# Spread zero rows for empty neighbour slots, and fewer, longer transfers for the query and key stacks

## The chip, the cores and the metric

The kernel runs on one core of one Trainium2 chip. The metric is the device time of one execution in microseconds (us). The median of three timed runs of the kernel before is 2785.38 us (2782.84 to 2788.39).

## What is computed

Eight graphs of 1024 nodes with 128 features go through two layers. Each layer is a graph step and a mixture of experts, each added to its input after a layer norm. Cut to what matters here:

```python
# layer 0, graph step: each node takes its first 25 neighbours in order of number
scores = jnp.where(A != 0, -arange(N), -inf)
vals, idx = jax.lax.top_k(scores, 25)
feats = where(vals > -inf, X[idx], -inf)          # empty slots count as nothing
agg = feats.max(axis=2)
agg = where(degree <= 25, maximum(agg, 0.0), agg) # a node with few neighbours: at least 0
out = relu(concat([X, agg]) @ W + b)
# layer 0: 8 experts, the 2 best of each node.  layer 1, graph step:
scores = einsum('bhqd,bhkd->bhqk', q, k) / sqrt(16)   # 8 heads of 16
ctx = softmax(where(adj > 0, scores, -1e9)) @ v
# layer 1: 6 experts, the 2 best of each node
```

## The kernel before

Nodes lie in 8 tiles of 128 (one node per partition). The five engines each follow one list of named steps, `ORDERS`, written out by hand for each of 12 passes; `name.t` is step `name` for tile t. In a pass one graph is in its attention, the next in its experts' mixture and score maxima, the next but one in its neighbour search, so the "whole" passes hold work of several graphs. An engine takes its steps strictly in this order, and a step that waits holds back all that stands behind it. SP issues nearly all plain transfers, in one queue; POOL issues the indirect ones.

**Neighbour search.** For tile t, ACT and PE find a class of the largest degree (`deg.t`, `class.t`). DVE (`find.t`, line 935 on) multiplies the adjacency by `countdown` = 1024 - column, takes the 8, 16 or 25 largest values by class and turns them into row numbers, `slot_idx` = 1024 - value (line 953). An empty slot has the value 0 and so names row 1024 of `table`, a row of zeros behind the 1024 normed input rows. POOL (`gather.t`, `fetch` at line 818) then issues one indirect transfer per slot: 128 rows of 512 B, one into each partition of `G`. `G` has two halves, so `gather.t` waits for the reduction of tile t-2. DVE (`pmax.t`, lines 973 to 990) waits for all slots of the tile (a small memset at line 647 holds the wait) and takes their maximum. `store_x` (line 739) writes the normed rows of the next graph to `table` once the last reduction is done, and the next graph's `gather.0` waits for it.

In all there are 792 such transfers: 8 tiles of 25 slots, 18 of 16 and 38 of 8. The indirect transfers of the mixture (`scatter`, line 846, and `collect`, line 862; 16 of each per graph) move the same 128 rows of 512 B, every row another one.

**Stacks.** Queries and keys of a graph are split in three bf16 parts each (`split_parts`, lines 1178 to 1182). `sp.i` (line 757) stores the three parts of queries (i = 0) or keys (i = 1) to `parts_dram`; ACT may write the key parts (`qk.1`, line 1364) only when the queries' store has landed, as both use `parts`. `stack.g` (line 769) then loads, for 4 of the 8 heads, six pairs of parts into the 96 rows of `QS` and `KS` (in the last graph `W_sb` and `home`): 12 transfers, each of 16 rows and 4 pieces of 2 KB a row. PE's steps `s.t.h` (line 1590) multiply them, and DVE takes the maxima (line 1258). SP's next loads (`load_mask`, `load_adj`, `w1`, `xs`) stand behind the stack in its queue. `load_adj.1` also waits for the keys' store.

Of the kernel before, what the change touches and what calls it, by code (L numbers as in the profile page):

```python
# [28 lines left out]
SLOTS = 25  # L29
TOP = 32  # L30
ROUNDS = TOP // 8
ROWS = NODES + 1
E0, HID0 = 8, 512
HC = HID0 // P
E1, RH = 6, 64
# [1 line left out]
HEADS, D = 8, 16  # L37
PARTS = 3
PAIRS = 6
QPART = [0, 1, 0, 1, 2, 0]  # L40
KPART = [0, 0, 1, 1, 0, 2]
SROWS = PAIRS * D
GH = 4
BIG = float(2 ** 30)
# [182 lines left out]
def signals(step):  # L227

    k = step[0]
    H = lambda *key: [("H", key, 1)]  # L230
    Y = lambda *key: [("Y", key, 1)]
    A = lambda *key: [("A", key, 1)]
    if k == "lnv":
        return [("var", step, 1)]
    if k == "sq":
        return [("sq", step, 1)]
    if k == "ln":
        return [("xn0" if step[1] == 0 else "xn", step, 1)]
    if k == "gT":
        return sum([H("xn", hf) + H("agg", hf) for hf in range(2)], [])  # L240
    if k == "gnn":
        return H("gnn", 0) + H("gnn", 1)
    if k == "gnn_add":
        return [("x1", step, 1)]
    if k == "load_res":
        return [("resx", step, 16)]
    if k == "load_x":
        return [("xin", step, 16)]
    if k == "again":
        return [("xrow", step, 16)]  # L250
    if k == "store_x":
        return [("tab", step, 16)]
    if k == "load_adj":
        return [(f"adj{int(step[1] in ASIDE)}", step, 16)]
    if k == "load_mask":
        return [("adjm", step, 16)]
    if k == "mask":
        return [("adjmf", step, 1)]
    if k == "find":
        return [("adjf", step, 1), ("idx", step, 1)]  # L260
    if k == "deg":
        return [("dg", step, 1)]
    if k == "class":
        return H(*step) + [("cat", step, 1)]
    if k == "pmax":
        return [(f"gat{step[1] % 2}", step, 16 * SLOTS), ("aggr", step, 1)]
    if k == "qT":
        return H("ta", 0) + H("ta", 1) + H("tq", 0) + H("tq", 1)
    if k == "qk":
        i = step[1]  # L270
        return H("qk", i, 0) + H("qk", i, 1) + [("q1", ("q1", i, 0), 1), ("q1", ("q1", i, 1), 1)]
    if k == "sp":
        return [("parts", step, 1), ("pd", step, 16)]
    if k == "stack":
        return [(f"stack{step[1]}", step, 16 * 2 * PAIRS)]
    if k == "v":
        return H("v", 0) + H("v", 1)
    if k == "t0":
        return H("t0", 0) + H("t0", 1)
    if k in ("t1", "r1"):  # L280
        return H(*step) if len(step) > 1 else H(k, 0) + H(k, 1)
    if k in ("lg0", "lg1"):
        return H(*step)
    if k in ("sm", "cha"):
        return [("dl", step, 1)]
    if k in ("smx", "ex"):
        return [("ed", step, 1)]
    if k == "chb":
        return [("wts", step, 1)]
    if k == "wt":  # L290
        return H("wT", *step[1:])
    if k == "b":
        return [("H", ("b", step[1], hf), 1) for hf in (step[2:] or range(2))]
    if k == "rank":
        return A("rank") + [("mk", ("cha", 0), 1)]
    if k == "dest":
        return [("bk", step, 1)]
    if k == "xs":
        return [(f"xl{step[1] % 2}", step, 16)] + ([("sca", ("scatter",), 16 * 2 * TILES)] if step[1] == 0 else [])
    if k == "w1":  # L300
        return [(f"w1{step[1] % HOMES}", step, 16)]
    if k in ("xT", "up"):
        return H(*step)
    if k == "dn":
        return Y("yb", step[1] // HTILES) if step[1] % HTILES == 0 else []
    if k == "ys":
        return [(f"yst{step[1] % 2}", step, 16)]
    if k == "mix":
        return [(f"col{step[1]}", step, 16 * TILES)]
    if k == "s":  # L310
        return A(*step)
    if k == "mparts":
        return [("mp", step, 1)]
    if k == "mT":
        return A("mT")
    if k == "mc":
        return [("ms", step, 16 * PARTS)]
    if k == "st":
        return A(*step, 0) + A(*step, 1)
    if k == "av":  # L320
        return Y("av", step[1], step[2]) if step[3] == 0 else []
    if k == "finb":
        return H("ctx", step[1], step[2])
    if k == "projt":
        return H("ctxT", step[1])
    if k == "projm":
        return H("proj", step[1])
    if k in ("u1", "u2"):
        return H(*step)
    if k == "y1":  # L330
        return Y(*step)
    if k == "store":
        return [("out", step, 16)]
    return []
# [39 lines left out]
def graph_kernel(nc, x, adj, gW, gb, Wg, bg, W1, b1, W2, b2, Wq, Wk, Wv, Wo, bo,  # L374
                 rw1, rb1, rw2, rb2, ew1, eb1, ew2, eb2, ew3, eb3, out):
    ctx = ExitStack()
    with ctx:
# [3 lines left out]
        def sem(name):  # L381
            return ctx.enter_context(nc.semaphore(name))
# [1 line left out]
        table = nc.dram_tensor("table", (ROWS, C), F32, kind="Internal").ap()  # L384
        xs_dram = nc.dram_tensor("xs_dram", (SORTED, C), F32, kind="Internal").ap()
        ys_dram = nc.dram_tensor("ys_dram", (SORTED, C), F32, kind="Internal").ap()
        parts_dram = nc.dram_tensor("parts_dram", (2, PARTS, P, NODES), BF16, kind="Internal").ap()


        gW_sb = sb("gW_sb", [P, 2, C])  # L390
# [71 lines left out]
        WT = sb("WT", [2 * TILES * EP, P])  # L462
        tmp = sb("tmp", [P, HALF])
        bias_rows = tmp[:, 0:P]
        zrows = tmp[0:1, P:2 * P]
        HB = sb("HB", [P, 2, HC, HALF])

        adjm = sb("adjm", [P, NODES], I32)
# [43 lines left out]
        s_w = sem("weights_loaded")  # L512
        s_const = sem("constants_made")
        s_zero = sem("sorted_rows_zeroed")
        s_zrow = sem("zero_row_stored")
        s_ident = sem("identity_zeroed")
        s_made = sem("vector_constants_made")
        s_btp = sem("bias_transposed")
# [118 lines left out]
        x_v = x.rearrange("b (t p) c -> b p t c", p=P)  # L637
        adj_v = adj.rearrange("b (t p) m -> b t p m", p=P)
        out_v = out.rearrange("b (t p) c -> b p t c", p=P)
        parts_v = parts_dram.rearrange("s k (h d) n -> s k d h n", d=D)  # L640
        half = [slice(0, HALF), slice(HALF, NODES)]
        htiles = [slice(0, HTILES), slice(HTILES, TILES)]
        block = ctx.enter_context(nc.Block())
# [28 lines left out]
            late_loads.append((bias_diag[t * EP:t * EP + E0, t % HTILES, :], b2))  # L672
            late_loads.append((bias_diag[(TILES + t) * EP:(TILES + t) * EP + E1, t % HTILES, :], eb3))
        N_LOADS = 16 * (len(loads) + len(late_loads))
        N_CONST = 8

        @block.sync
        def _(sp):
            def body(ps, b, step):
                kind = step[0]  # L680
                if kind == "load_x":
# [3 lines left out]
                    if b == -4:  # L685
                        for t in range(2):
                            sp.dma_start(adjacency[t], adj_v[0, t, :, :]).then_inc(S[f"adj{int(t in ASIDE)}"], 16)
                        sp.wait_ge(s_const, N_CONST)
                        sp.dma_start(table[NODES:ROWS, :], zrows).then_inc(s_zrow, 16)
                elif kind == "again":  # L690
                    stored = at(ps, "tab")
                    if ps.near:
# [57 lines left out]
                elif kind == "load_mask":  # L750
                    t = step[1]
                    sp.wait_ge(*at(ps, "adjmf", ("mask", t - 1) if t >= 1 else None))
                    sp.dma_start(adjm[:, :], adj_v[b + 1, t, :, :]).then_inc(S["adjm"], 16)
                elif kind == "sp":
                    i = step[1]
                    sp.wait_ge(*at(ps, "parts", step))
                    sp.dma_start(parts_dram[i, :, :, :].rearrange("k p n -> p k n"),
                                 parts[:, :, :]).then_inc(S["pd"], 16)
                elif kind == "stack":
                    g = step[1]  # L760
                    stored = at(ps, "pd", ("sp", 1))
                    if ps.att and not ps.apart:
                        seen = is_taken(ps, ("st", 1, g, TILES - 1, 1))
                        sp.wait_ge(*seen)
                    sp.wait_ge(*stored)
                    mine = slice(g * GH, (g + 1) * GH)
                    for i, (stack, which) in enumerate(zip(stacks_of(b + 1), (QPART, KPART))):
                        for j, k in enumerate(which):
                            sp.dma_start(stack[D * j:D * j + D, mine, :],
                                         parts_v[i, k, :, mine, :]).then_inc(S[f"stack{g}"], 16)  # L770
                elif kind == "mc":
                    sp.wait_ge(*is_taken(ps, ("mT",)))
                    for k in range(PARTS):
                        sp.dma_start(stacks_of(b + 1)[0][SROWS + k:SROWS + k + 1, :, :].rearrange("o h n -> o (h n)"),
                                     mT[0:HEADS * TILES, k, :]).then_inc(S["ms"], 16)
                elif kind == "store":
                    sp.wait_ge(*is_taken(ps, ("y1", N1 - 1)))
                    sp.dma_start(out_v[b, :, :, :], residual_of(b)[:, :, :]).then_inc(S["out"], 16)
# [7 lines left out]
        def _(pool):  # L786
# [3 lines left out]
            pool.memset(before[:, :], 1.0).then_inc(s_ident, 1)  # L790
            pool.memset(tmp[:, 0:2 * P], 0.0).then_inc(s_const, 1)
            pool.memset(bias_diag[:, :, :], 0.0).then_inc(s_const, 1)
            pool.iota(countdown[:, :], pattern=[[-1, NODES]], base=NODES, channel_multiplier=0,
                      allow_small_or_imprecise_dtypes=True).then_inc(s_const, 1)
            pool.iota(eidx[:, :, :], pattern=[[0, TILES], [1, EP]], base=0, channel_multiplier=0,
                      allow_small_or_imprecise_dtypes=True).then_inc(s_const, 1)
# [86 lines left out]
        def _(dve):  # L883
# [48 lines left out]
            def find(ps, t, b):  # L932
# [13 lines left out]
                with dve.If(which > 0):  # L946
                    settle(dve.match_replace(score[:, :], tp[:, 0:few], score[:, :], 0.0))
                    settle(dve.max(tp[:, few:some], score[:, :]))
                    with dve.If(which > 1):
                        for r in range(some // 8, ROUNDS):  # L950
                            settle(dve.match_replace(score[:, :], tp[:, 8 * r - 8:8 * r], score[:, :], 0.0))
                            settle(dve.max(tp[:, 8 * r:8 * r + 8], score[:, :]))
                dve.tensor_scalar(slot_idx[:, t, :], tp[:, 0:SLOTS], -1.0, float(NODES),
                                  ALU.mult, ALU.add).then_inc(S["idx"], 1)

                dve.tensor_scalar(kept(b + 3)[:, t:t + 1], tp[:, 0:1], 0.0, None, ALU.is_gt)
# [756 lines left out]
```

## Time and profile before

| | |
|---|---|
| median of three runs | 2785.38 us |
| the profiled execution | 2763.13 us, of it span 2761.3 us |
| PE busy | 2057.2 us (75%) |
| DVE busy | 1787.0 us (65%) |
| ACT busy | 1230.9 us (45%) |
| POOL busy | 1111.4 us (40%), 817.9 of it in the 792 neighbour transfers |
| DMA engines' time, hardware queue (SP) | 26.1% of 16 engines |
| DMA engines' time, software queue (POOL) | 23.7% of 16 engines |

The span is that of the first to the last instruction of one profiled execution; its time is 22 us under the median of the timed runs. Stages differ: until about 410 us the program searches and runs a mixture with no attention beside it; from 680 to 2140 us lie the five whole passes of 290 us; after 2140 us no search is left.

### The profile page before, as it was taken

What the parts mean: (1) busy time and instruction counts of PE and PEld (TensorE: products, weight loads), DVE (VectorE), ACT (ScalarE), POOL (GpSimd) and SP (SyncE); (2) the same over time, 40 slices, a digit from 0 to 9 for tenths busy, and PEclk for the clock granted to TensorE, in tenths of its full rate; (3) what the DMA queues carried; (4) which work ended last, traced back from release to release, by engine and by line L of the source; (5) the groups of instructions that cost most, each with busy time, mean ns of one, the idle gap of its engine ahead of it and who ended that gap; (6) DMA issues with size and microseconds to landing.
All of it is one profiled execution on the core that took longest, in us unless ns stands there. A gap on an engine that the chain in (4) does not pass through costs nothing.

```text
span 2761.3 us, 45517 instructions
## 1 busy us (share of the span) xinstructions
PE 2057.2 (75%) x14226; PEld 1249.6 (45%) x14226; DVE 1787.0 (65%) x5212; ACT 1230.9 (45%) x2299; POOL 1111.4 (40%) x1207
## 2 busy tenths in 40 slices
PE   0013332687878898888888887888798989996898
PEld 0013331364546544664365544654465556441454
DVE  3455255787668866886688677885787367628614
ACT  1103211244744574546454664356355644651364
POOL 5757654754653266425552466146532200200000
PEclk9996765688889997999899997999899999996999
DMA  3766956772866267635673468527651243131000
GB/s 74 118 125 115 120 103 128 130 160 81 130 132 142 57 130 136 134 89 97 120 152 107 94 122 127 129 81 113 137 128 55 67 110 92 55 61 36 17 2 8
DMA packets 203352, 277.10 MB, mean 100 GB/s; under 512 B 30255, under 2 KB 126924, under 8 KB 203084
## 3 DMA queue, kind: packets, MB, share of 16 engines
q1 hardware_dynamic: 169548, 205.17, 26.1%
q0 software_dynamic: 33536, 68.75, 23.7%
q8 instruction: 120, 1.97, 0.3%
q14 instruction: 148, 1.21, 0.2%
HBM read 229.89 MB, written 43.52 MB: 99 GB/s over the span
## 4 chain that ended last, share of the span: by engine, by line
PE 35%; DVE 30%; issue 17%; POOL 7%; ACT 5%; DVEq 3%; DMA 3%; POOLq 1%; ACTq 0%; SPq 0%
DVE tmp L1258 14%; PE PY L1626 7%; PE PA L1612 7%; PE PA L1615 6%; POOL G L818 6%; PE PY L1684 2%; ACT HB L1414 2%; PE PA L1590 2%; PE PH L1676 2%; PE PY L1578 2%; PE PH L1568 2%; DVE G L973 2%; DMA parts<-in_adj 1%; DVE residual L1166 1%; DVE score L941 1%
## 5 line engine op out<-in xcount | busy, mean ns | idle before, releaser
L818 POOL DMA_INDIRECT G<-table,slot_idx x792 | 817.9, 1033 | 267.7 <-issue 265.3
L1414 ACT ACTIVATE HB<-PA 128x1024 f32<-128x1024 f32 x512 | 497.8, 1020 | 248.3 <-PE PA L1615 247.7
L1258 DVE CUSTOM_DVE_ANT_0 tmp<-PA,mask 128x1024 bf16<-128x1024 f32 x448 | 548.4, 1224 | 85.8 <-issue 85.8
L651 POOL TENSOR_TENSOR pool_pad<-pool_pad 1x1 f32<-1x1 f32 x143 | 31.3, 227 | 909.8 <-DVE dve_pad L990 351.1
L1612 PE MATMUL PA<-QS,KS 99*128 99x512 bf16 x896 | 355.5, 397 | 38.6 <-ACT HB L1414 22.5
L1590 PE MATMUL PA<-KS,QS 96*128 96x512 bf16 x896 | 287.9, 424 | 123.2 <-DVE MX L1258 115.8
L1615 PE MATMUL PA<-identb,mask 128*128 128x128 bf16 x3584 | 359.3, 224 | 0.0
L1615 PEld LDWEIGHTS PA<-identb,mask 128*128 128x128 bf16 x3584 | 286.8, 100 | 118.6 <-issue 16.5
L1394 ACT ACTIVATE home<-PH,mparts 128x128 f32<-128x128 f32 x736 | 209.1, 369 | 254.2 <-PE PH L1568 254.1
L1626 PE MATMUL PY<-HB,VS 128*32 128x512 f32 x2048 | 282.2, 626 | 0.5 <-ACT HB L1414 0.5
L1568 PE MATMUL PH<-XT,home 128*128 128x128 f32 x1472 | 223.8, 302 | 47.7 <-ACT XT L1387 25.3
L1568 PEld LDWEIGHTS PH<-XT,home 128*128 128x128 f32 x1472 | 205.2, 214 | 75.9 <-issue 37.7
L1437 ACT ACTIVATE parts<-PH,bias_T 128x512 f32<-128x512 f32 x192 | 131.7, 686 | 237.8 <-PE PH L1676 175.2
L647 DVE MEMSET dve_pad<- 1x1 f32 x668 | 39.3, 59 | 288.4 <-DMA G<-table,slot_idx 181.0
L1578 PE MATMUL PY<-W_sb,home 128*128 x1472 | 206.0, 286 | 10.7 <-ACT home L1394 8.7
L1578 PEld LDWEIGHTS PY<-W_sb,home 128*128 128x128 f32 x1472 | 196.0, 203 | 24.4 <-issue 16.7
L1590 PEld LDWEIGHTS PA<-KS,QS 96*128 96x128 bf16 x896 | 75.2, 103 | 276.7 <-DVE MX L1258 208.2
L1612 PEld LDWEIGHTS PA<-QS,KS 99*128 99x128 bf16 x896 | 89.0, 99 | 186.8 <-ACT HB L1414 140.5
L846 POOL DMA_INDIRECT xs_dram<-xn,dest x128 | 130.9, 1023 | 40.3 <-issue 40.3
L862 POOL DMA_INDIRECT G<-ys_dram,dest x128 | 127.8, 999 | 40.1 <-issue 40.1
L1684 PEld LDWEIGHTS PY<-ew_sb,parts 128*128 128x128 f32 x768 | 98.3, 196 | 84.2 <-ACT parts L1437 55.7
L1467 PE MATMUL PH<-excess,ones 128*1 128x2 f32 x128 | 12.2, 165 | 165.1 <-ACT excess L1333 158.8
(205 smaller groups left out, 2964.2 us busy)
## 6 DMA issues: line engine op xcount, KB each, us to landing
home<-in_L_ffn_W SPq DMA_DIRECT2D x184, 256.0 KB, 5.2
adjm<-in_adj SPq DMA_DIRECT2D x64, 512.0 KB
adj_sb<-in_adj SPq DMA_DIRECT2D x40, 512.0 KB
G<-table,slot_idx POOLq DMA_INDIRECT x792
parts<-in_adj SPq DMA_DIRECT2D x24, 512.0 KB, 6.7
home<-xs_dram SPq DMA_DIRECT2D x48, 256.0 KB, 6.0
ys_dram<-HB SPq DMA_DIRECT2D x48, 256.0 KB, 4.3
parts_dram<-parts SPq DMA_DIRECT2D x16, 768.0 KB
```

The source lines that it names most:

```text
L818: pool.indirect_dma_start(G[:, t % 2, s, :], None, table, bass.IndirectOffsetOnAxis(slot_idx[:, t, s:s + 1], axis=0), bounds_check=ROWS - ...
L1258: ins = dve.tensor_tensor_reduce(out=junk, in0=psum(ps, step)[:, :], in1=mask_of(b + 1)[:, t, :], scale=1.0, scalar=LOWEST, op0=ALU.add, o ...
L1394: ins = act.activation(hid[j % HIDDEN][:, c * P:(c + 1) * P], psum(ps, step)[:, c * P:(c + 1) * P], ACT.Gelu, bias=bias_of[:, k, n:n + 1])
L1414: act.activation(HB[:, kc % 2, 2 * pr:2 * pr + 2, :], psum(ps, key)[:, :].rearrange("p (h q) -> p h q", h=2), ACT.Exp, scale=float(D) ** - ...
L1437: act.activation(HE[:, k, :], psum(ps, step)[:, :], ACT.Relu, bias=bias_T[:, col + e:col + e + 1]).then_inc(*emptied(ps, step))
L1568: ins = pe.matmul(psum(ps, step)[:, c * P:(c + 1) * P], W1_home[:, j % HOMES, c * P:(c + 1) * P], rows, start=True, stop=True)
L1578: ins = pe.matmul(psum(ps, ("yb", q))[:, r * C:(r + 1) * C], hid[j % HIDDEN][:, c * P:(c + 1) * P], W2_sb[:, expert[j], c, :], start=(c == ...
L1590: ins = pe.matmul(psum(ps, step)[:, half[hf]], queries[0:SROWS, h, t * P:(t + 1) * P], keys[0:SROWS, h, half[hf]], start=True, stop=True)
L1612: pe.matmul(o, keys[0:SROWS + PARTS, h, kc * P:(kc + 1) * P], queries[0:SROWS + PARTS, h, half[qh]], start=True, stop=False)
L1615: ins = pe.matmul(o[:, qt * P:(qt + 1) * P], mask_of(b)[:, qh * HTILES + qt, kc * P:(kc + 1) * P], identb[:, :], start=False, stop=(qt == ...
L1626: ins = pe.matmul(psum(ps, key)[32 * hh:32 * hh + 32, :], VS[:, kc, (D + 1) * (g * GH + hh):(D + 1) * (g * GH + hh) + 32], HB[:, kc % 2, h ...
L1684: ins = pe.matmul(psum(ps, step)[:, tt * C:(tt + 1) * C], HE[:, 2, tt * P:(tt + 1) * P], ew_sb[:, 2, e, :], start=True, stop=True)
```

## The change

Two things change, both in what transfers touch.

1. The table has 1024 rows of zeros behind its 1024 rows instead of one. `countdown` becomes 1024 + 8p - column for partition p, and a new column `pad_row` = 1024 + 8p stands where 1024 stood, so a filled slot names the same row as before and an empty slot of partition p names row 1024 + 8p, 4 KB from its neighbour's. The zero rows are stored once, at the start, by one transfer of 512 KB in place of 512 B. POOL makes `pad_row` with one more `iota`; the instruction at line 953 takes its second operand from a column instead of a constant.
2. `parts_dram` is laid out part, d, head, node instead of part, head, d, node. So the four heads of a stack lie in one piece of 8 KB per row. The store becomes three transfers (one per part) with the same 2 KB pieces. A stack is 6 transfers: of the queries parts 0 to 2, 0 to 1 and 0 (48, 32 and 16 rows), of the keys part 0 three times, part 1 twice and part 2 once; the repeats come by a source dimension of step 0. The order of the six pairs changes, their set does not.

```diff
-ROWS = NODES + 1
+APART = 8
+ROWS = NODES + P * APART
-QPART = [0, 1, 0, 1, 2, 0]
-KPART = [0, 0, 1, 1, 0, 2]
+RUNS = [(0, 3), (3, 2), (5, 1)]
-        parts_dram = nc.dram_tensor("parts_dram", (2, PARTS, P, NODES), BF16, kind="Internal").ap()
+        parts_dram = nc.dram_tensor("parts_dram", (2, PARTS, D, HEADS, NODES), BF16, kind="Internal").ap()
-        zrows = tmp[0:1, P:2 * P]
+        zrows = tmp[:, P:2 * P]
+        pad_row = sb("pad_row", [P, 1])
...
-                        sp.dma_start(table[NODES:ROWS, :], zrows).then_inc(s_zrow, 16)
+                        sp.dma_start(table[NODES:ROWS, :].rearrange("(p r) c -> p r c", r=APART),
+                                     zrows.unsqueeze(1).to_broadcast([P, APART, C])).then_inc(s_zrow, 16)
...
-                    sp.dma_start(parts_dram[i, :, :, :].rearrange("k p n -> p k n"),
-                                 parts[:, :, :]).then_inc(S["pd"], 16)
+                    for k in range(PARTS):
+                        sp.dma_start(parts_dram[i, k, :, :, :].rearrange("d h n -> h d n"),
+                                     parts[:, k, :]).then_inc(S["pd"], 16)
...
-                    for i, (stack, which) in enumerate(zip(stacks_of(b + 1), (QPART, KPART))):
-                        for j, k in enumerate(which):
-                            sp.dma_start(stack[D * j:D * j + D, mine, :],
-                                         parts_v[i, k, :, mine, :]).then_inc(S[f"stack{g}"], 16)
+                    queries, keys = stacks_of(b + 1)
+                    for part, (first, n) in enumerate(RUNS):
+                        rows = slice(D * first, D * (first + n))
+                        sp.dma_start(queries[rows, mine, :].rearrange("r h n -> r (h n)"),
+                                     parts_dram[0, 0:n, :, mine, :].rearrange("k d h n -> (k d) (h n)")).then_inc(S[f"stack{g}"], 16)
+                        sp.dma_start(keys[rows, mine, :].rearrange("r h n -> r (h n)"),
+                                     parts_dram[1, part:part + 1, :, mine, :].rearrange("k d h n -> k d (h n)").to_broadcast(
+                                         [n, D, GH * NODES])).then_inc(S[f"stack{g}"], 16)
...
-            pool.iota(countdown[:, :], pattern=[[-1, NODES]], base=NODES, channel_multiplier=0,
+            pool.iota(countdown[:, :], pattern=[[-1, NODES]], base=NODES, channel_multiplier=APART,
+                      allow_small_or_imprecise_dtypes=True).then_inc(s_const, 1)
+            pool.iota(pad_row[:, :], pattern=[[0, 1]], base=NODES, channel_multiplier=APART,
...
-                dve.tensor_scalar(slot_idx[:, t, :], tp[:, 0:SLOTS], -1.0, float(NODES),
+                dve.tensor_scalar(slot_idx[:, t, :], tp[:, 0:SLOTS], -1.0, pad_row[:, 0:1],
```

SP's queue at the first stack loads, before; a row gives line, destination and source, and the destination's extents:

```order
L757 DMA parts_dram<-parts 128x3x1024 x2
L749 DMA parts<-in_adj 128x1024
L769 DMA QS<-parts_dram 16x4x1024 x6
L769 DMA KS<-parts_dram 16x4x1024 x6
L769 DMA QS<-parts_dram 16x4x1024 x6
```

And the same place now, from the two stores to the first `load_adj` behind the stacks:

```order
L759 DMA parts_dram<-parts 8x16x1024 x6
L750 DMA parts<-in_adj 128x1024
L772 DMA QS<-parts_dram 48x4096
L774 DMA KS<-parts_dram 48x1x4096
L772 DMA QS<-parts_dram 32x4096
L774 DMA KS<-parts_dram 32x1x4096
L772 DMA QS<-parts_dram 16x4096
L774 DMA KS<-parts_dram 16x4096
```

No step moves past another: each store is three transfers with an outer extent of 8 in place of one with 128, and each stack is three pairs of transfers, queries and keys in turn, where six of queries stood ahead of six of keys. In the built program the sources of the first two key transfers have the extents 3x16x4096 and 2x16x4096, the first with step 0.

## Rows read from the trace of the kernel before

**Rows 1.** The page: span, the software queue's total, the chain by engine, the gathers.

```profile
span 2761.3 us, 45517 instructions
...
q0 software_dynamic: 33536, 68.75, 23.7%
...
PE 35%; DVE 30%; issue 17%; POOL 7%; ACT 5%; DVEq 3%; DMA 3%; POOLq 1%; ACTq 0%; SPq 0%
...
L818 POOL DMA_INDIRECT G<-table,slot_idx x792 | 817.9, 1033 | 267.7 <-issue 265.3
...
G<-ys_dram,dest POOLq DMA_INDIRECT x128, 2.6
```

**Rows 2.** Busy time in the whole passes: length, PE, PEld, DVE, ACT, POOL, clock, DMA.

```profile
680.00:2140.00 1460.00, 1259.44 (x8866) 770.86 (x8863) 1087.66 (x3198) 773.63 (x1435) 686.38 (x739) 0.92 0.57 115
```

**Rows 3.** DMA by queue in 29:40, 50:62, 225:247: packets, MB, share of 16 engines.

```profile
q0 software_dynamic: 256, 0.52, 17.5%
...
q0 software_dynamic: 264, 0.57, 66.5%
...
q0 software_dynamic: 480, 0.98, 13.5%
```

**Rows 4.** Waits of DVE for gathers: whole span, 410:680, 680:2100 (total, times, longest).

```profile
DVE dve_pad L647 <- DMA G<-table,slot_idx: 181.0, 20, 32.3
...
DVE dve_pad L647 <- DMA G<-table,slot_idx: 18.6, 2, 17.0
...
DVE dve_pad L647 <- DMA G<-table,slot_idx: 31.4, 6, 6.9
```

**Rows 5.** Timelines (start, us, engine) of POOL, DVE, SP over the first graph's search.

```profile
27.66 1.58 POOL L818 DMA_INDIRECT G<-table,slot_idx  x1 [1.44 <-issue]
...
166.83 0.99 POOL L818 DMA_INDIRECT G<-table,slot_idx  x1 [0.30 <-issue]
...
176.12 0.06 DVE L647 MEMSET dve_pad<- 1x1 f32 x1 [3.32 <-DMA G<-table,slot_idx]
...
178.11 0.06 DVE L990 MEMSET dve_pad<- 1x1 f32 x1 [0.28 <-issue]
...
180.86 0.40 SPq L739 DMA_DIRECT2D table<-XT  x1
```

**Rows 6.** Timelines of POOL, DVE and ACT in the second graph's search.

```profile
334.30 0.18 POOL L651 TENSOR_TENSOR pool_pad<-pool_pad 1x1 f32<-1x1 f32 x1 [12.02 <-DVE dve_pad L990]
...
368.37 1.00 POOL L818 DMA_INDIRECT G<-table,slot_idx  x1 [0.30 <-issue]
...
375.38 0.06 DVE L647 MEMSET dve_pad<- 1x1 f32 x1 [9.70 <-DMA G<-table,slot_idx]
...
330.90 0.60 ACT L1404 ACTIVATE HB<-PY 128x512 f32<-128x512 f32 x1 [32.06 <-DMA ys_dram<-HB]
```

**Rows 7.** A whole pass: timelines of DVE and PE, and PE's windows (length, busy, clock).

```profile
1062.56 0.06 DVE L647 MEMSET dve_pad<- 1x1 f32 x1 [6.66 <-DMA G<-table,slot_idx]
...
1067.58 0.61 PE L1612 MATMUL PA<-QS,KS 99*128 99x512 bf16 x1 [4.07 <-DVE MX L1258]
...
1080.00:1090.00 10.00, 7.46 (x16) 0.53 0.38 109
```

**Rows 8.** Store and stack: DMA in 2415.8:2419.4, 2419:2435.5, 0:13; timelines of ACT, SP, PE.

```profile
q1 hardware_dynamic: 400, 0.79, 58.4%
...
q1 hardware_dynamic: 960, 1.57, 74.1%
...
DMA packets 1330, 1.57 MB, mean 121 GB/s; under 512 B 49, under 2 KB 1074, under 8 KB 1330
...
972.83 1.08 ACT L1364 ACTIVATE parts<-PH 128x512 bf16<-128x512 f32 x2 [2.24 <-DMA parts_dram<-parts]
...
1035.87 2.67 SPq L769 DMA_DIRECT2D QS<-parts_dram  x6
...
1062.47 1.04 PE L1590 MATMUL PA<-KS,QS 96*128 96x512 bf16 x4
```

More of the change, by code:

```diff
@@ L272, in signals @@
     if k == "sp":
-        return [("parts", step, 1), ("pd", step, 16)]
+        return [("parts", step, 1), ("pd", step, 16 * PARTS)]
     if k == "stack":
-        return [(f"stack{step[1]}", step, 16 * 2 * PAIRS)]
+        return [(f"stack{step[1]}", step, 16 * 2 * len(RUNS))]
     if k == "v":
@@ L514, in graph_kernel @@
         s_zero = sem("sorted_rows_zeroed")
-        s_zrow = sem("zero_row_stored")
+        s_zrow = sem("zero_rows_stored")
         s_ident = sem("identity_zeroed")
@@ L639, in graph_kernel @@
         out_v = out.rearrange("b (t p) c -> b p t c", p=P)
-        parts_v = parts_dram.rearrange("s k (h d) n -> s k d h n", d=D)
         half = [slice(0, HALF), slice(HALF, NODES)]
@@ L674, in graph_kernel @@
         N_LOADS = 16 * (len(loads) + len(late_loads))
-        N_CONST = 8
+        N_CONST = 9
         @block.sync
```

## The prediction

> **What bounds the kernel now.** I read the page first: the chain that ended last lies on PE for 35%, DVE 30%, the issue of instructions 17%, POOL 7% [rows 1]. No engine is the bound throughout, so the second view is busy time by stage. In the five whole passes PE is busy 1259 of 1460 us at a clock of 0.92 [rows 2]: there PE sets the end, and what idles it costs time. The third view is the waits. DVE waits 181.0 us for `G` in 20 places, of which 18.6 us lie in 410:680 and 31.4 us in the whole passes [rows 4]; so 131.0 us lie before 410 us, where no attention covers them. The fourth view is the DMA by queue.
>
> The last shows what is wrong with the gathers. A gather moves 64 KB, on each of 16 engines one piece of 4 KB (8 rows of 512 B), and half of the queue's packets carry data. In 29:40, early slots, 128 pieces took 17.5% of 16 x 11 us, 241 ns each; in 225:247, where only scatters run and every row differs, 198 ns; in 50:62, late slots, 66.5% of 192 us over 132 pieces, 967 ns [rows 3]. The amount is the same in each; what grows from early to late slots is the number of empty ones, which all read row 1024. Over the span 23.7% of 16 x 2761.3 us is 10,471 us in 16,768 pieces [rows 1]; taking 4,096 mixture pieces at 0.2 us off leaves 9,650 us for 12,672 gather pieces, 760 ns on average. POOL issues a gather every 1.3 us (1.00 and 0.30 of idle, [rows 6]), so slots at about 1 us and more queue up, and the tile's last slot lands long after its issue.
>
> **Part 1, zero rows apart.** I assume that a row which only one partition reads costs what distinct rows cost, 0.20 to 0.24 us, and that a tile's last slot then lands 2.6 us after its issue, as `collect` does [rows 1].
>
> First graph, until the table is stored again: the last slot is issued at 166.83 and DVE has it at 176.12, 9.3 us later [rows 5]. At 2.6 and some 0.4 for the semaphore, 6.3 go. The reduction is done at 178.11, the store is issued at 180.86 [rows 5]: SP's own queued loads are late by 2.7, and the same slow pieces hold them; these go too (between 0 and 2.7). From 27.66 to 167.82 POOL issues 97 gathers, which at 1.3 us are 126.1 of 140.2; eight tiles' pads and waits fill the other 14.1, and 0.75 a tile, 6.1 in all, I leave for pads. 8.0 go: these are waits that end with a late tile. Together 17.0, between 9 and 17.
>
> Second graph, to 378: `gather.5` waits 12.02 us for `pmax.3` [rows 6]; 12.2 with its pad. `gather.6` waits some 1.5. The last slot is issued at 368.37 and had at 375.38, 7.0 us later; 3.0 is left, so 4.0 go [rows 6]. Together 17.7. The 32.06 us that ACT waits for a store of `ys_dram` [rows 6] end in the same stretch (the store shares the engines with slow pieces), and go with them; I count nothing more for it.
>
> Third graph, 410:680: one wait of 17.0 us of two [rows 4]. PE and DVE have other work there, so of it I take 8, between 3 and 15.
>
> Whole passes: six waits, 31.4 us. In the one at 1062.56 DVE waits 6.66 us and PE in turn 4.07 for DVE's maxima [rows 7]. By that share, 0.61, the six cost 19.2. The bounds are 10 (half is lost to the next wait, POOL's or ACT's) and 41: all of 31.4, and 3 us at each of three places for the clock, since PE's 7.46 us in 1080:1090 ran at 0.53 [rows 7] and would be 4.3 at 0.92.
>
> The new instructions: the 512 KB store at the start stands in SP's queue behind the first adjacency loads, and POOL's first gather needs indices some 20 us later; nothing of it shows. Line 953's column operand is on DVE in 64 places. No row shows what it adds; from above it is the 0.06 us of a whole 1x1 instruction [rows 5], 3.8 in all, from below 0, and I take 1, as a tile's `find` is seldom what POOL waits for.
>
> **Part 2, the store.** In 2415.8:2419.4 lies the last graph's store of 768 KB with nothing beside it: 400 packets are 384 pieces of 2 KB and 16 completions, and 58.4% of 3.6 us [rows 8] is 2.1 us of moving on each engine, 48 KB at 23 KB/us. Now each of the three transfers has an outer extent of 8. In 0:13 the page's count of packets under 512 B is 49 [rows 8], which is 3 x 16 completions of whole transfers and 1 for the one-row store of the zero row: a transfer uses as many engines as its outer extent. So the store has 8 engines, 96 KB each, and +2.1 us; at best it stays (0), at worst the other 1.5 us of the window double too (3.6). `qk.1` on ACT waits for it, 2.24 us at 972.83 [rows 8]: ACT is already there when it lands. Of eight such waits I read five where the landing comes within 1 us of ACT's copy; one full and four half delays are 6, at most 5 x 2.1 = 10.5. SP's two more issues, 0.45 us each as 2.67 for six shows [rows 8], lie inside the first transfer's move.
>
> **Part 2, the stacks.** Before: 768 pieces of 2 KB; in 2419:2435.5 they and their 192 completions took 74.1% of 264 us [rows 8], so each engine moves its 96 KB in 12.2 us. SP's issue falls from 12 x 0.45 = 5.3 us to 2.7, and the queue behind it (`load_mask`, `load_adj`) moves up by 2.7. The queries now go in 48, 32 and 16 rows, all engines. The key transfers have outer extents of 3, 2 and 16: by the same reading of extents, engine 0 gets 24 + 128 + 16 + 128 + 8 + 8 = 312 KB. An engine's pace is 23 KB/us in the store and 96 KB / 12.2 = 7.9 in the stacks now, where 16 rows take each transfer. At 23 the keys take 13.6 us, at 7.9 39.5, against 12.2 now. I take 23: what is slow now is a piece of 2 KB into the same few rows, and the new pieces fill a whole row each. Were the queries' share slow beside them, or two slow engines alternate, 23 us (13.6 KB/us, about the middle) is the worse bound of the forecast; beyond it the slower rival begins. In the pass of rows 8 the stack is issued at 1035.87 and first used at 1062.47: 26.6 us, where it needs about 16.5, so 10.1 are to spare [rows 8]. About five of 16 stacks have 5 or less. Of those the 1.4 us show, less what the earlier issue gives back: 2 in all. From above, 10.8 - 2.7 - 5 = 3.1 for each, 15 in all; from below -5 (the queue behind moves up).
>
> Here the Trainium skill speaks against the change: "DMA: Bandwidth & Descriptors", section "Rules for kernel authors", says that a leading zero-stride broadcast of c copies keeps the whole transfer on at most c engines. The trace agrees in the one-row store, with its 49th small packet [rows 8]. What the engines' pace then makes of it is the slower rival below; taken without it (keys over 16 engines at 23 KB/us, about 4 us) the sum would be better by the 2 us.
>
> **Sum.** 17.0 + 17.7 + 8 + 19.2 = 61.9 gained; 6 + 2 + 1 = 9 lost; net 53. Against the profiled execution, 2763.1, that is 2710; the median of the runs lies 22.3 us higher, and I apply the same difference to it: 2785.4 - 53 = **2732**.
>
> **The rivals.** *The late stages gain nothing.* In the whole passes a DVE that waits no more for `G` may wait for POOL's issue or PE be busy anyway (1259 of 1460). Then 42.7 - 9 = 34 are left: 2752. For it: PE waits only 4.07 of 6.66. Against it: PE's wait is by name on DVE's maxima behind `G`.
>
> *Rows apart don't help.* The spread rows could still meet in one place of the memory, or the late slots be slow for another reason than the shared row. Then only the costs stay: 2785 + 9 = 2794. Against it: the table's own filled rows lie over 512 KB too, as the zero rows now do, and took 241 ns in the same kind of transfer [rows 3].
>
> *Keys on few engines (slower).* If an engine moves no faster than it did in the stacks before, 96 KB in 12.2 us, 7.9 KB/us, 312 KB take 39.5 us, 27 more; less 10.1 to spare, 17 late for each of 16 stacks, 272 in all: 2785 - 55 + 272 = 3002. PE would wait at line 1590 for the stack. It decides where 16 x late exceeds 55: 3.4 us beyond the 10.1, a stack of 12.2 + 13.5 = 25.7 us, 12.1 KB/us and engine. Against it: the store's pieces went at 23.
>
> **How the numbers follow.** Forecast 0.69; late stages gain nothing 0.13; rows don't help 0.07; keys late 0.11. About 0.2%, 5.6 us, is what a measurement of this kernel can tell from no change. The range takes the forecast's bounds: gains 61.9 up to 62 + 7 + 22 = 91 and costs 4 at the best, 2785 - 87 = 2698; gains down to 9 + 13.7 (without the landing at the end) + 3 + 10 = 36 and costs of 10.5 + 15 + 4 at the worst, 2779, which all at once is unlikely: 2773. It includes the first rival and leaves out the other two, 0.18: **2695 to 2773**. Faster 0.69 + 0.13 and a little less, 0.82; slower by over 0.2% 0.14 (the last two, less what lands near zero); same 0.04.
>
> **What would show it.** The software queue's share falls from 23.7% to about 9% (12,672 x 0.235 + 4,096 x 0.2 us of 44,180), with no stretch of late slots over 0.3 us a piece; DVE's waits for `G` fall from 181 to under 90, the rest being the issue pace of 1.3 us; `gather.5` no longer waits 12 us and ACT no longer 32 for `ys_dram`; the second search ends 35 us sooner. The store moves for 4.2 us rather than 2.1, and ACT's wait at line 1364 grows by 2. A stack is 15 to 17 us from its first issue to landing. It would be wrong if pieces of late slots stay near 1 us, if PE waits for stacks at line 1590, if key pieces crowd on three engines for over 25 us, or if PE's idle in the whole passes comes back under another name.

## The result, and the profile after

The changed kernel takes 2740.07 us (median of 4 runs, 2734.76 to 2742.22) where the kernel before takes 2786.61 in the same job: a ratio of 0.984, interval 0.982 to 0.986, 46.5 us less. The forecast was 2732, the range 2695 to 2773. A later job ran both again, 2736.64 against 2761.68 (ratio 0.991, 0.990 to 0.993). The changed kernel had moved by 3 us and the kernel before by 25, so the gain is 46.5 us in one job and 25.0 in the other; more on that below.

The page after, in its parts that answer to [rows 1]: span, the software queue's total, the chain by engine, the gathers.

```profile
span 2738.5 us, 45454 instructions
...
q0 software_dynamic: 33536, 68.75, 9.3%
...
DVE 30%; PE 26%; issue 19%; POOL 12%; DMA 4%; ACT 4%; DVEq 4%; POOLq 1%; SPq 1%; ACTq 0%
...
L826 POOL DMA_INDIRECT G<-table,slot_idx x792 | 819.4, 1035 | 263.4 <-issue 260.1
```

The same bytes in the same packets now take 9.3% of the engines' time in place of 23.7%. In 50:62, the late slots of [rows 3]:

```profile
q0 software_dynamic: 297, 0.59, 17.8%
```

That is 17.8% of 192 us over some 144 pieces, 237 ns each, where it was some 920: the 0.57 MB that [rows 3] show for the kernel before are 139 pieces of 4 KB, not the 132 that the prediction divided by to get 967. The gathers were repaired as forecast. But PE's share of the chain fell from 35 to 26%, and the waits point to the reason. First PE's (line 1598 was 1590), then DVE's and ACT's (lines 1186 and 1372 were 1178 and 1364); columns are total, times, longest:

```profile
PE PA L1598 <- DMA KS<-parts_dram: 23.3, 4, 11.5
...
PE PA L1598 <- DMA home<-parts_dram: 10.3, 2, 8.1
```

```profile
DVE dve_pad L647 <- DMA G<-table,slot_idx: 133.2, 18, 29.3
...
DVE tmp L1186 <- ACT parts L1372: 75.4, 11, 9.7
```

```profile
ACT parts L1372 <- DMA parts_dram<-parts: 38.5, 7, 11.1
```

In the kernel before, over the whole span:

```profile
DVE tmp L1178 <- ACT parts L1364: 40.9, 8, 8.3
...
ACT parts L1364 <- DMA parts_dram<-parts: 11.3, 3, 6.9
...
PE PA L1590 <- DMA KS<-parts_dram: 2.7, 1, 2.7
```

PE now waits 33.6 us for stacks, by name, only 5.2 of it in the whole passes (650:2060). ACT waits 38.5 us for the store of the query parts, and DVE 75.4 for ACT's copies behind it, where it was 2.7, 11.3 and 40.9. Not all of DVE's rise belongs to the store: with the zero rows alone DVE waits 51.1 us there, ACT 8.2, and PE not at all for stacks.

A table by stage: the issue by SP of the store of the next graph's rows to the table, or of a graph's output. The first column is the time in the kernel before, the others the difference to it in the changed kernel and in three experiments.

| place | before | changed | zero rows alone | stacks on 16 engines | stores and stacks on 16 |
|---|---|---|---|---|---|
| table stored, end of the first search | 180.86 | -17.5 | -17.6 | -16.8 | -15.4 |
| end of the second search | 382.86 | -30.2 | -31.7 | -32.7 | -30.9 |
| end of the third | 641.13 | -39.5 | -37.5 | -47.5 | -38.5 |
| output of graph 0 | 937.98 | -34.5 | -40.2 | -44.0 | -42.3 |
| output of graph 2 | 1517.26 | -33.2 | -56.4 | -45.8 | -60.9 |
| output of graph 4 | 2113.74 | -40.6 | -76.7 | -59.4 | -85.0 |
| output of graph 6 | 2608.61 | -19.8 | -76.6 | -59.1 | -85.0 |
| output of graph 7 | 2757.67 | -22.8 | -76.6 | -62.1 | -84.9 |

The changed kernel has its whole gain by 641 us. The whole passes bring 1 us more, and after 2114 it gives 18 us back. With the zero rows alone the five whole passes gain 39 us more, and nothing is lost behind them. Each column is one profiled execution, and three of the kernel before differ by up to 6 us at a place. The profiles of the later job, each against that job's own, have the same pattern with other sizes: the changed kernel gains 41 us by 641, 11 in the whole passes, and gives 29 back; with the zero rows alone the whole passes gain 52.

### The profile page after: what moved, and what is told of

The parts are those of the page before. It is cut to its first block, busy times and chain, and to the rows that moved or that the text cites. A ratio compares the mean times of both kernels' runs of the same rounds, so it can differ in the third digit from the quotient of the medians.

```text
span 2738.5 us, 45454 instructions
## 1 busy us (share of the span) xinstructions
PE 2055.6 (75%) x14226; PEld 1243.9 (45%) x14226; DVE 1791.3 (65%) x5212; ACT 1231.3 (45%) x2299; POOL 1113.6 (41%) x1208
## 4 chain that ended last, share of the span: by engine, by line
DVE 30%; PE 26%; issue 19%; POOL 12%; DMA 4%; ACT 4%; DVEq 4%; POOLq 1%; SPq 1%; ACTq 0%
DVE tmp L1266 14%; POOL G L826 10%; PE PY L1634 4%; PE PA L1620 4%; PE PA L1623 4%; PE PY L1692 2%; PE PA L1598 2%; ACT HB L1422 2%; DVE G L981 2%; PE PY L1586 2%; PE PH L1684 1%; DVE residual L1174 1%; PE PH L1576 1%; DMA home<-parts_dram 1%; DMA parts_dram<-parts 1%
## 5 line engine op out<-in xcount | busy, mean ns | idle before, releaser
L1623 PEld LDWEIGHTS PA<-identb,mask 128*128 128x128 bf16 x3584 | 290.3, 101 | 121.6 <-issue 21.9
L1576 PE MATMUL PH<-XT,home 128*128 128x128 f32 x1472 | 219.4, 298 | 12.7 <-ACT XT L1395 4.5
L1586 PEld LDWEIGHTS PY<-W_sb,home 128*128 128x128 f32 x1472 | 192.4, 200 | 17.4 <-issue 9.6
L647 DVE MEMSET dve_pad<- 1x1 f32 x668 | 39.2, 59 | 219.9 <-DMA G<-table,slot_idx 133.2
L1174 DVE SCALAR_TENSOR_TENSOR residual<-PY,wts,residual 128x128 f32<-128x128 f32 x384 | 108.1, 344 | 35.2 <-PE PY L1692 28.7
```

Source lines behind the costliest of these rows:

```text
L1174: ins = dve.scalar_tensor_tensor(out=res_f[:, t, :], in0=psum(ps, key)[:, tt * C:(tt + 1) * C], scalar=wts[1][:, TILES + t, e:e + 1], in1= ...
L1576: ins = pe.matmul(psum(ps, step)[:, c * P:(c + 1) * P], W1_home[:, j % HOMES, c * P:(c + 1) * P], rows, start=True, stop=True)
L1586: ins = pe.matmul(psum(ps, ("yb", q))[:, r * C:(r + 1) * C], hid[j % HIDDEN][:, c * P:(c + 1) * P], W2_sb[:, expert[j], c, :], start=(c == ...
L1623: ins = pe.matmul(o[:, qt * P:(qt + 1) * P], mask_of(b)[:, qh * HTILES + qt, kc * P:(kc + 1) * P], identb[:, :], start=False, stop=(qt == ...
```

## The experiments

**The zero rows alone.** The kernel before with part 1 of the diff and no more.

> The kernel before with only the zero rows apart; store and stacks as before. Theory 1 (all of the gain is the gathers', and the new store and stacks give part of it back): the changed kernel's 33.6 us of PE waiting for stacks go away, so about 2710 us, between 2700 and 2722; the software queue's share is 9 to 10%. Rival (the waits for stacks only took the place of other waits, part 2 is free): 2740, within 6. Rival (part 2 brought a share of the gain): 2750 or more.

Measured: 2684.22 us (2679.38 to 2686.53) against 2781.77, ratio 0.965 (0.963 to 0.966). It is 56 us faster than the changed kernel, more than any of the expectations. Run again beside the changed kernel on one chip, it took 2681.94 against 2736.64:

> The zero rows alone again, on the same chip as the changed kernel: 2684 within 5, so that the new store and stacks cost 56 us on one chip, between 50 and 62.

> The changed kernel again, beside the next two on the same chip: 2740 within 6 if it, like the other kernels with zero rows apart, does not follow the difference in before (2740 and 2786 together in the first job). If it follows before, it moves with it by up to 20.

So the new store and stacks cost 54.7 us there and 55.9 between the first two jobs. Neither kernel follows the kernel before in its change from job to job. Its waits of DVE for gathers in the whole passes (650:2033, to be held against 31.4 in [rows 4]):

```profile
DVE dve_pad L649 <- DMA G<-table,slot_idx: 3.3, 1, 3.3
```

And its chain, in which PE has its share back:

```profile
PE 36%; DVE 31%; issue 15%; POOL 8%; ACT 5%; DVEq 3%; POOLq 1%; DMA 0%; ACTq 0%
```

**The new store and stacks alone**, with one zero row (part 1 undone, of which one line):

```diff
-ROWS = NODES + P * APART
+ROWS = NODES + 1
```

> The changed kernel with the one zero row put back; new store and stacks alone. Theory 1: slower than before by 15 to 35 us, 2800 to 2820, since a stack lands about 9 us later and the stores 4 us later (with the slow gathers some of it hides beside other waits). Rival, part 2 is free: 2787 within 6. Rival, part 2 helps: under 2780.

Measured: 2843.67 us, ratio 1.022 (1.020 to 1.024), 62 slower. PE's waits (this kernel's line 1593):

```profile
PE PA L1593 <- DMA KS<-parts_dram: 64.5, 10, 12.7
...
PE PA L1593 <- DMA home<-parts_dram: 9.5, 2, 6.7
```

In 12 places PE waits 74.0 us for stacks. The sign is as expected and the size about twice that (62 where 15 to 35 were expected): the cost of part 2 is at least as large without part 1 as with it, so little of it hides beside slow gathers.

**Keys on 16 engines.** The rows of a stack are put in the order d, part. PE sums over them, so any order does, if queries and keys have the same. The 6 transfers and their 8 KB pieces stay; the sources' extents are now 16x3x4096, 16x2x4096 and 16x4096. The lines are cut to the source patterns:

```diff
-    parts_dram[0, 0:n, :, mine, :].rearrange("k d h n -> (k d) (h n)")
+    parts_dram[0, 0:n, :, mine, :].rearrange("k d h n -> d k (h n)")
...
-    parts_dram[1, part:part + 1, :, mine, :].rearrange("k d h n -> k d (h n)").to_broadcast([n, D, GH * NODES])
+    parts_dram[1, part:part + 1, :, mine, :].rearrange("k d h n -> d k (h n)").to_broadcast([D, n, GH * NODES])
```

> The changed kernel with the stacks' rows in the order d, part in place of part, d: the same 6 transfers of 8 KB pieces, but every source has an outer extent of 16. If the keys on 3 and 2 engines are what makes a stack late: it lands within 16 us of its first issue (20 to 28 in the changed kernel), PE waits under 12 us for stacks (33.6), and the time is 2740 - 20 = 2720, between 2710 and 2730. If it is the long pieces or the few rows of a transfer that are slow, the landing stays at 20 us or more and the time at 2740 within 6.

Measured: 2698.7 us (2689.65 to 2700.88), 41 less than the changed kernel, twice what was expected. PE waits for stacks 2.8 us in two places (2.0 and 0.8). The last graph's first stack is the clearest place, since nothing else is moved beside it. In the changed kernel (2397.0:2416.7; the first row is the engines' busy share in 40 slices, in tenths):

```profile
DMA  0091999989990202111121121202111111000000
...
q1 hardware_dynamic: 261, 1.57, 36.0%
```

and its two parts, 2397:2404.4 and 2404.4:2416.7:

```profile
q1 hardware_dynamic: 172, 0.96, 71.9%
...
q1 hardware_dynamic: 89, 0.61, 14.5%
```

With the keys on 16 engines (2367.5:2379.9):

```profile
DMA  0000799099979969799379595959594730000000
...
q1 hardware_dynamic: 288, 1.57, 73.0%
```

In the changed kernel all engines work for some 6 us, and then two or three go on alone for 12: 14.5% of 16 engines is 2.3 of them. The packets name it too: 261 less 192 pieces are 69 completions (small packets, one from each engine in use at a transfer's end), 3 x 16 of the queries and 16 + 3 + 2 of the keys. Each of the few runs fast enough once it is alone: 0.61 MB in 14.5% of 16 x 12.3 us, 21 KB/us. But while all work, an engine moves only 11 KB/us (0.96 MB in 71.9% of 16 x 7.4 us), and with the keys on 16 engines it stays so to the end (1.57 MB in 73.0% of 16 x 12.4 us). With 16 engines the same 1.57 MB are there 12.3 us after the first issue, in the changed kernel after 19.6, in the kernel before after 14.2.

PE shows the end of the same wait, in the last two graphs of the changed kernel:

```profile
2179.60 1.03 PE L1598 MATMUL PA<-KS,QS 96*128 96x512 bf16 x2 [6.59 <-DMA KS<-parts_dram]
...
2416.69 1.04 PE L1598 MATMUL PA<-home,W_sb 96*128 96x512 bf16 x2 [8.13 <-DMA home<-parts_dram]
```

**The store on 16 engines too.** The columns of the query and key weights are turned once, so that the 128 rows of `parts` come in the order d, head and one transfer with an outer extent of 128 stores them (waits, semaphores and the copy of the weights to `XB` are cut here):

```diff
-    for k in range(PARTS):
-        sp.dma_start(parts_dram[i, k, :, :, :].rearrange("d h n -> h d n"), parts[:, k, :])
+    sp.dma_start(parts_dram[i, :, :, :, :].rearrange("k d h n -> (d h) k n"), parts[:, :, :])
...
+    for i in range(2):
+        act.activation(Wat_sb[:, i, :].rearrange("c (d h) -> c d h", d=D),
+                       XB[:, P * i:P * i + P].rearrange("c (h d) -> c d h", d=D), ACT.Copy)
```

> As the run before, and the columns of the query and key weights are turned once so that the 128 rows of parts come in the order d, head: the store is one transfer again with an outer extent of 128. If the store's 8 engines cost time too: it lands 3.6 us after its issue again (7 to 9 in the changed kernel), and the time falls by another 4 to 15 us, to 2705 to 2716, at or under that of the zero rows alone. If the store's lateness is hidden: the same time as the run before within 5.

Measured: 2681.38 us (2678.19 to 2684.81), another 17.3 less where 4 to 15 were expected, and 2.8 under the zero rows alone (the runs overlap). So 8 KB pieces and half as many transfers are worth nothing that these runs can tell where all engines carry them: a stack lands 12.5 to 15 us after its first issue in most places, 13 to 16 before. The store of the changed kernel (2389.9:2397.1, the last graph's; [rows 8] has its equal at 58.4% of 3.6 us):

```profile
q1 hardware_dynamic: 408, 0.79, 37.1%
```

24 of the packets are completions, 3 x 8. 37.1% of 16 x 7.2 us is 42.7 us, 5.3 on each of 8 engines where it was 2.1. Its landing comes 7 to 9.7 us after the first issue in all 16 stores, 3.5 to 5.4 before, 3.5 to 4.7 here. ACT waits for it in the third graph, in the changed kernel:

```profile
942.87 1.09 ACT L1372 ACTIVATE parts<-PH 128x512 bf16<-128x512 f32 x2 [5.16 <-DMA parts_dram<-parts]
```

and with the wide store the first of the same two copies waits for PE instead:

```profile
930.88 0.60 ACT L1383 ACTIVATE parts<-PH 128x512 bf16<-128x512 f32 x1 [1.00 <-PE PH L1526]
```

**The store alone on 16 engines**, keys on 3 and 2 as in the changed kernel:

> The changed kernel with only the store of parts on all engines again (128 rows outermost); the keys still come over 3 and 2 engines. If store and keys delay the same chain one after the other, their costs add: 2740 - 17 = 2723, between 2715 and 2730, and PE still waits 25 us or more for stacks. If the late stacks hide the late stores: 2740 within 6.

Measured: 2712.8 us (2710.83 to 2714.62), just under the 2715 to 2730 expected. It is 23.8 less than the changed kernel in a job where before took the same 2762, and still 31 above store and stacks on 16. PE's waits for stacks fall to 14.5 us:

```profile
PE PA L1609 <- DMA KS<-parts_dram: 11.0, 6, 4.4
...
PE PA L1609 <- DMA home<-parts_dram: 3.5, 2, 2.3
```

Expected were 25 or more. The two costs, 31 for the keys with a wide store and 17 for the store with wide keys, add to 48; together they make 59 (2740.07 - 2681.38). The two are late one behind the other, as the pass of [rows 8] shows: from the issue of the queries' store to the stack's first issue are 66.7 us before and 73.4 in the changed kernel; from there to the stack's landing 15.1 and 23.8. The stack's 11.5 us of room shrink to 1.2, for both. That the 11 us beyond the sum come from room spent twice is argued from this pass, not shown. By the places of the table, the five whole passes gain 1 us in the changed kernel, 12 with the keys wide, 22 with the store wide and 47 with both (the store-wide kernel, which is no column there, by its own profile); behind them the changed kernel loses 18 us, the one with the store wide 8, and the two with the keys wide nothing. So the larger part of both costs lies in the whole passes, and behind them only the kernels with narrow keys lose.

**What of the zero rows matters.** 512 B apart instead of 4 KB (`APART = 1`), and only four rows, each read by 32 partitions:

> The zero rows alone, but 512 B apart instead of 4 KB (128 rows in 64 KB). If it matters only that partitions do not share a row: the same as with 4 KB, 2684 within 6, with late slots at 0.2 to 0.3 us a piece. If rows close together still meet in one place of the memory: late slots over 0.5 us a piece and 2700 to 2770.

> The zero rows alone, but only four of them, 128 KB apart, each read by 32 partitions. If a shared row serves its readers one after the other, a piece of a late slot takes a quarter of what the single row made of it, about 0.3 us, which is under the 1.3 us between two issues: the time is 2684 within 8. If any sharing is slow, late slots stay at 0.9 us or more and the time is 2740 or more.

Measured: 2680.07 us (2678.17 to 2682.43) packed, 2689.87 (2683.7 to 2691.58) with four. The software queue in 50:62, packed, then with four rows:

```profile
q0 software_dynamic: 288, 0.59, 17.2%
```

```profile
q0 software_dynamic: 288, 0.59, 24.4%
```

The distance is of no account here. Four rows cost 325 ns a piece, one row cost some 920, 128 rows 229. Of the 9.8 us between the two, 4.7 lie ahead of the first gather (32.53 in place of 27.79), where the making of four values keeps POOL; the rest I leave open, as the two profiled executions differ by 1.8 us only.

**The best of them.** Stores and stacks on 16 engines with the rows packed:

> Store and stacks on 16 engines, and the zero rows 512 B apart: what the experiments point to. Either part gave 3 to 4 us at most, inside what the intervals tell: 2678 within 5, the same as the zero rows alone or up to 7 us less. If long pieces or packed rows are worth anything of their own, it lies under 2676.

Measured: 2678.3 us (2667.78 to 2682.4), ratio 0.970 (0.967 to 0.972) in a job where the zero rows alone took 2681.94. As expected it is not to be told from them.

**The kernel before, twice more.**

> The kernel before, unchanged, profiled once more. The zero rows alone made 97 us by the runs but 77 between the two profiled executions, 62 by the prediction. If the first profiled execution of before was a short one by chance, this one has a span of 2775 to 2785, and the 15 to 22 us more lie in some of the whole passes (641 to 2114 in the first profile), as longer waits for G or a lower clock there. If profiling itself shortens it, the span is 2761 within 5.

> The kernel before once more. Its times in three jobs were 2786, 2782 and 2763 us, and both profiled executions (2763 and 2762) belong to the fast kind. If this job runs it near 2782, the profile shows where those 20 us lie: expected are longer pieces of the late slots (software queue's time up by some 5% from 654 us in the first profile) and the loss in the whole passes. If it is near 2763 again, its profile agrees with the first within 5 and the cause stays open.

Measured: 2761.67 and 2762.24 us, spans of 2759.9 and 2760.4, in jobs where the median of before was 2763 and 2762. Along the table's places they are within 4 and within 6 us of the first profile. In the first two jobs before took 2786 and 2782. So the first profile was no short one by chance: before has two levels some 20 us apart by job. The three later jobs ran on three chips, so chip and job can't be told apart. No profile of the kernel before at the longer level was had. The kernel with one zero row and the new stacks ran in a job with the longer time, and in its 50:62, where no store or stack runs yet, stand

```profile
q0 software_dynamic: 255, 0.53, 71.6%
```

129 pieces of 1.06 us, where the three profiles of before have 0.92 to 0.96. So late slots were longer there. But its second search, which ends ahead of the first store, ends only 5.0 us later than before's in the table; where the rest of the 20 us lies stays open.

## Why the forecast came out, step by step

The time lies in the range, 8 us above the forecast, and the mechanism of part 1 was right. That the number came so near is luck, in two ways.

First, two errors of opposite sign: part 1 gained 97.6 us (2781.77 - 2684.22) by the job's runs, 79.7 in the later job and 76.6 in the profiles, where the sum had 61.9; part 2 cost 54 to 62, where the sum had 8. By the profiles they don't cancel: the sum made 2710 of the profiled 2763.1, and the changed kernel's profiled execution is 2740.18, a net gain of 23 us and not 53.

Second, the step that added 22.3 us because the runs of the kernel before lay that far above its profile. It took this difference to hold for the changed kernel too, and it does not: the changed kernel's profiled execution and its median are the same (2740.18 and 2740.07). This hid most of the 30 us that the sum was off; in the later job, where before takes 2762, the gain is 25.0. One of the prediction's own signs of being wrong also came: PE waits for stacks, 33.6 us.

- **The shared row.** Right. Late slots fell from some 920 to 237 ns a piece and the queue's share to 9.3%, against about 9 forecast. The rival "rows apart don't help" is out.
- **First graph, 17.0.** Measured 17.5 (15.1 with the zero rows alone in the later job).
- **Second graph, 17.7.** The changed kernel gained 12.7 there, with the zero rows alone 14.1. `gather.5` no longer waits and ACT's 32 us for `ys_dram` are gone, but the term was 4 to 5 too high; which of its pieces, the rows don't tell.
- **Third graph, 8.** 9.3 in the changed kernel, 5.7 with the zero rows alone.
- **Whole passes, 19.2.** Without part 2 they gain 39.2. The five passes by PE's busy time and clock (length, busy, clock, DMA share; one pass and the sum), before and with the zero rows alone:

```profile
1227.17:1517.26 290.09, 253.31 (x1778) 0.92 0.58 117
...
sum 1472.61, PE 1266.81; mean PE 253.36
```

```profile
1181.40:1460.84 279.44, 244.71 (x1778) 0.96 0.45 121
...
sum 1433.38, PE 1244.95; mean PE 248.99
```

  The same matmuls take 21.9 us less at a granted clock of 0.92 to 0.96 by pass, where it was 0.91 to 0.92; the other 17.4 are idle time, which is what the term counted (19.2). It failed in leaving the clock out of the value and giving it 9 us in the bound. That the clock rose since PE waits less is argued, not shown by itself. In the changed kernel the passes are as long as before, and the same matmuls take as long:

```profile
sum 1471.55, PE 1268.99; mean PE 253.80
```

- **DVE's waits for `G` "under 90".** Wrong: 133.2. Of it 115.7 us lie ahead of 410 us, where it was 131.0: in the searches DVE has nothing else to do and waits for POOL's issue of 1.3 us a slot. These waits stay while the time goes, and this was no measure of the gain.
- **Line 953, 1.** Its median went from 180 to 240 ns (line 961 now), 3.8 us over 64 places, the prediction's upper bound; how much of it the time feels was not measured.
- **The store, 6.** The sign and the 8 engines were right, the size was not: it moves 5.3 us on each, not 4.2, its three issues take 2.0 to 2.4 us, and 7 to 9.7 us pass to landing. The step that failed is "one full and four half delays", with the keys' store left out of the chain. Measured: 17 with the stacks wide, 24 to 27 with them narrow.
- **The stacks, 2.** This is the step that failed most. The extents gave 3 and 2 engines, and the pace of an engine, 23 KB/us, was near the 21 measured once the few engines are alone. But 312 KB at that pace was taken as the whole time. While all 16 work, some 6 us, an engine moves 11 KB/us, and engine 0 has most of its 312 KB still to move then: 19.6 us to landing with nothing beside it, 20 to 29 with other traffic (36 where two stacks are issued one behind the other), against 12.3 to 15 in most places on 16 engines. The reason given for 23, that the new pieces fill a whole row, is not what the runs show: the same 8 KB pieces go at 11 KB/us where all 16 engines work, at 21 where two or three do. And the 10.1 us "to spare" were counted for the stack alone, while the stores ahead of it had used 6.6 of them. Measured: 31 with the wide store, 41 with the narrow one.
- **The slower rival** (keys on few engines) had the right mechanism and place, and the Trainium skill, "DMA: Bandwidth & Descriptors", section "Rules for kernel authors", gave the rule behind it: a leading zero-stride broadcast of c copies keeps a transfer on at most c engines. The runs agree, with 3 and 2 completions. Its price, 272 us, needed 7.9 KB/us to the end, and the engines went at 21 once alone: the keys cost 31 to 41 us, and with the stores 54.7 to 55.9, 57 to 69% of part 1's gain and not all.
- **The first rival** (late stages gain nothing, 2752) nearly describes what the changed kernel does in the whole passes (1 us gained, 11 in the later job), but for another reason than it named: not PE's load, but the stores and stacks.

## What to carry to other kernels

Padding of an index list should not point at one row: pieces of late slots took some 920 ns with one row, 325 with four, 229 with 128, and a store of `ys_dram` for which ACT waited 32 us stood beside the backlog. When transfers are merged, look at the outer extents of both sides: extents of 3, 2 and 8 here left 3, 2 and 8 engines at work, extents of 16 and 128 all 16. Here the order of contraction rows and of weight columns was free, and choosing it won back what the merge had lost, while the merge itself gained nothing that the runs can tell. Two steps that are late one behind the other should be added before they are held against the room. And a sum worked out from one profile should be held against a profile: a difference between runs and profile of the old kernel need not be one of the new.

## What the runs showed of the hardware

- Readers of one DRAM row slow each other by their number, not by nearness of rows: a piece of a late slot took some 920 ns with one row for 128 partitions, 325 with 32 partitions a row, 229 to 237 with one a row, and 512 B apart (229) was as fast as 4 KB (237).
- A transfer with an outer extent of 3, 2 or 8 had 3, 2 or 8 completions. The key transfers on 3 and 2 engines shared these with the queries for some 6 us, at 11 KB/us an engine, and then went on alone at 21: 0.61 MB took 12.3 us at 14.5% of the engines.
- The kernel with the shared row ran at 2782 to 2786 in two jobs and at 2762 to 2763 in two others; those without it differed by 2 to 3 us between jobs of both kinds.
